# A gated MLP with slices of up and gate: the two sums accumulated in turns of three matmuls instead of one after the other

**Profiler page.** The page is one execution under the profiler, slowest core; times in us unless marked ns, Lnnn a source line. Parts: engine busy times, 40 slices in busy tenths (PEclk is TensorE's granted clock), DMA queues, the critical chain, the costliest instruction groups (busy, mean ns, idle before and its releaser), DMA issues.

```text
span 2737.4 us, 35338 instructions
## 1 busy us (share of the span) xinstructions
PE 2701.6 (99%) x12428; PEld 2234.0 (82%) x12428; DVE 1285.1 (47%) x1793; ACT 930.6 (34%) x1166; POOL 0.2 (0%) x4
## 2 busy tenths in 40 slices
PE   6999999999999999999999999999999999999999
PEld 5888888888888888888888888888888888999898
DVE  5444444444444443444444444434444344555565
ACT  3333323333333332333323333323333323333444
POOL 0000000000000000000000000000000000000000
PEclk9999999999999999999999999999999999999999
DMA  4323323323232333232333233333223323343454
GB/s 168 103 90 103 105 96 108 100 93 111 96 99 101 96 100 108 96 108 84 108 101 101 97 108 96 100 98 106 98 91 102 106 96 101 124 130 127 139 178 154
DMA packets 79086, 295.91 MB, mean 108 GB/s; under 512 B 8912, under 2 KB 9040, under 8 KB 78928
## 3 DMA queue, kind: packets, MB, share of 16 engines
q1 hardware_dynamic: 78912, 295.24, 33.1%
q10 hardware_dynamic: 144, 0.28, 0.0%
HBM read 261.93 MB, written 33.55 MB: 108 GB/s over the span
## 4 chain that ended last, share of the span: by engine, by line
PE 98%; DVE 1%; DMA 0%; issue 0%; ACT 0%; SPq 0%; DVEq 0%; ACTq 0%
PE y_ps L278 9%; PE y_ps L280 9%; PE y_ps L279 9%; PE up_ps L278 9%; PE gate_ps L278 9%; PE up_ps L280 9%; PE up_ps L279 9%; PE gate_ps L280 9%; PE gate_ps L279 9%; PE o_ps L280 5%; PE o_ps L278 5%; PE o_ps L279 5%; PE a_ps L278 1%; PE a_ps L279 1%; PE a_ps L280 1%
## 5 line engine op out<-in xcount | busy, mean ns | idle before, releaser
L375 ACT ACTIVATE w_hi<-w_raw 128x1536 fp32r<-128x1536 f32 x283 | 419.8, 1483 | 260.5 <-PE y_ps L280 258.3
L547 DVE TENSOR_TENSOR w_lo<-w_raw,w_hi 128x1536 fp32r<-128x1536 f32 x283 | 495.7, 1752 | 0.0
L621 DVE SCALAR_TENSOR_TENSOR hid<-gate_ps,w_bias,silu 128x512 f32<-128x512 f32 (+2 forms) x280 | 197.0, 704 | 602.2 <-PE gate_ps L280 602.2
L278 PE MATMUL up_ps<-x_hi,w_hi 128*128 128x512 f32 (+2 forms) x1120 | 420.9, 376 | 11.9 <-DVE x_lo L558 10.9
L278 PE MATMUL y_ps<-hid_hi,w_hi 128*128 128x512 f32 (+2 forms) x1120 | 420.0, 375 | 1.0 <-DVE hid_lo L627 1.0
L279 PE MATMUL up_ps<-x_lo,w_hi 128*128 128x512 f32 (+2 forms) x1120 | 420.3, 375 | 0.0
L280 PE MATMUL up_ps<-x_hi,w_lo 128*128 128x512 f32 (+2 forms) x1120 | 420.3, 375 | 0.0
L280 PE MATMUL y_ps<-hid_hi,w_lo 128*128 128x512 f32 (+2 forms) x1120 | 420.0, 375 | 0.0
L278 PE MATMUL gate_ps<-x_hi,w_hi 128*128 128x512 f32 (+2 forms) x1120 | 419.8, 375 | 0.1
L279 PE MATMUL y_ps<-hid_lo,w_hi 128*128 128x512 f32 (+2 forms) x1120 | 419.6, 375 | 0.0
L279 PE MATMUL gate_ps<-x_lo,w_hi 128*128 128x512 f32 (+2 forms) x1120 | 419.6, 375 | 0.0
(11 more groups left out here) (99 smaller groups left out, 2589.4 us busy)
## 6 DMA issues: line engine op xcount, KB each, us to landing
w_raw<-we_dram SPq DMA_DIRECT2D x285, 771.0 KB, 4.4
x_raw<-xt_dram SPq DMA_DIRECT2D x132, 256.5 KB
out<-o_sb SPq DMA_DIRECT2D x128, 256.0 KB, 4.8
l_raw<-l_dram SPq DMA_DIRECT2D x1, 1792.0 KB, 9.2
con_b<-con_b_dram ACTq DMA_DIRECT2D x1, 272.0 KB, 2.9
con_a<-con_a_dram SPq DMA_DIRECT2D x1, 129.0 KB, 2.8
cond_sb<-cond_dram SPq DMA_DIRECT2D x1, 8.0 KB, 3.1
```

The costliest lines, as they stand in the source:

```text
L278: nc.tensor.matmul(ps, left_hi, right_hi, start=start, stop=False)
L375: nc.scalar.activation(w_hi[:, n % RING, :], w_raw[:, n % 2, 0:BIAS], ACT.Copy).then_inc(w_hi_ok, 1)
L547: nc.vector.tensor_tensor(w_lo[:, n % RING, :], w_raw[:, n % 2, 0:BIAS], w_hi[:, n % RING, :], ALU.subtract).then_inc(w_ok, 1)
L621: nc.vector.scalar_tensor_tensor(out=hid[:, j % 2, 0:n * S], in0=gate_ps[:, 0:n * S], scalar=w_bias[:, j % RING, 1:2], in1=silu[:, j % 2, ...
```

**Timings so far.**

- time, median of 3: 2737.14 us (2737.01 to 2738.09)
- span of the profiled execution: 2737.4 us
- TensorE matmul busy: 2701.6 us (99%), 12428 matmuls
- weight load busy: 2234.0 us (82%)
- VectorE busy: 1285.1 us (47%)
- ScalarE busy: 930.6 us (34%)
- granted TensorE clock: nine tenths or more of full speed in each fortieth of the span
- share of TensorE in the chain that ended last: 98%
- longest wait of TensorE, once, for the first x_lo: 10.9 us
- one weight load: 0.188 us

**Computes.**

```python
expert = jnp.argmax(opcode_onehot, axis=-1)
wu, wg, wd = W_up[expert], W_gate[expert], W_down[expert]       # (1024,512), (1024,512), (512,1024) per batch
up = jnp.einsum('bsd,bhd->bsh', x, wu) + bu[:, None, :]
gate = jnp.einsum('bsd,bhd->bsh', x, wg) + bg[:, None, :]
hidden = jax.nn.silu(up) * gate
x = x + jnp.einsum('bsh,bdh->bsd', hidden, wd) + bd[:, None, :]
...
out = jnp.einsum('btc,oc->bto', x, W_base) + b_base
h = jnp.einsum('btc,erc->bter', x, As)
lora = jnp.einsum('bter,eor,be->bto', h, Bs, w)
x = x + out + lora * 2.0
```

**Patch.** Chunk by chunk, three matmuls go to the bank of up and then three to that of gate. The wait for the hid before (`hid_f_ok`) now stands after the first three matmuls of up. What is multiplied and summed, and the order within each sum, is the same; on the other engines nothing is edited.

```diff
@@ -279,15 +279,22 @@
                 nc.tensor.matmul(ps, left_hi, right_lo, start=False, stop=False)
                 return nc.tensor.matmul(ps, left_lo, right_hi, start=False, stop=stop)
 
-            def up_or_gate(ps, t, n, j, at, done):
+            def up_and_gate(t, n, j):
                 k = j % RING
                 for c in range(DC):
-                    if at == UP and j == 0:
+                    if j == 0:
                         pe.wait_ge(x_ok, DC * t + c + 1)
-                    w = slice(at + c * P, at + (c + 1) * P)
-                    ins = product(ps[:, 0:n * S], w_hi[:, k, w], w_lo[:, k, w], x_hi[:, c, 0:n * S], x_lo[:, c, 0:n * S],
-                                   c == 0, c == DC - 1)
-                ins.then_inc(done, 1)
+                    for ps, at, done in ((up_ps, UP, up_ok), (gate_ps, GATE, gate_ok)):
+                        if c == 0 and at == GATE:
+                            pe.wait_ge(hid_f_ok, NJ * t + j)
+                        w = slice(at + c * P, at + (c + 1) * P)
+                        hi, lo = w_hi[:, k, w], w_lo[:, k, w]
+                        xh, xl = x_hi[:, c, 0:n * S], x_lo[:, c, 0:n * S]
+                        nc.tensor.matmul(ps[:, 0:n * S], hi, xh, start=c == 0, stop=False)
+                        nc.tensor.matmul(ps[:, 0:n * S], hi, xl, start=False, stop=False)
+                        ins = nc.tensor.matmul(ps[:, 0:n * S], lo, xh, start=False, stop=c == DC - 1)
+                        if c == DC - 1:
+                            ins.then_inc(done, 1)
 
             def sums_free(n, t):
 
@@ -340,9 +347,7 @@
                 for j in range(NJ):
                     pe.wait_ge(w_ok, NJ * t + j + 1)
                     pe.wait_ge(silu_ok, NJ * t + j)
-                    up_or_gate(up_ps, t, n, j, UP, up_ok)
-                    pe.wait_ge(hid_f_ok, NJ * t + j)
-                    up_or_gate(gate_ps, t, n, j, GATE, gate_ok)
+                    up_and_gate(t, n, j)
                     if j >= 1:
                         down(t, n, j - 1, back)
```

**After the run.** Slower: a run takes 3.2% more time than it did.

The changed kernel takes 2824.57 us (2821.6 to 2827.1), 1.0319 times the 2737.07 us of the kernel before (95% interval 1.0304 to 1.0333): 87.5 us slower. The forecast was slower too, but 2805 us with a range up to 2820.

What follows compares the result with a forecast made beforehand. TensorE was taken to bound the kernel; added waits of 56 us in 26 full tiles, 11 us in six narrower ones and about 0.5 each in three without a previous tile sum to 68 us, giving 2805 us, range 2786 to 2820.

Steps and rivals of the forecast that it cites:

- TensorE bounds the kernel, and the other slices cover the shift: TensorE busy 2701.6 of 2737.4 us; in seven of eight slices a down of twelve matmuls (2.8 us) covers the later silu.
- What holds hid: the y work, not silu alone: Between slices 0 and 1, two y_hi and the last y_lo precede hid; PE waits about 0.25 us for silu, then for hid.
- 2748 us for a kernel where y_lo does not hold hid: Alternative case at the join of slices 0 and 1: only some 0.3 us lost per tile, time about 2748 us.
- The size of the stop: about 2.15 us in a full tile with a tile before it, 56 us in 26: Between slices 0 and 1, PE waits 2.0 us in all; about 0.2 more for weights and refill; 26 x 2.15 = 56 us.
- That a stop costs only its own length and a refill: At the join of slices 0 and 1, the sum priced 2.0 us of waiting and about 0.2 to load weights and refill.
- Turns between two banks cost nothing and bring nothing: Rival given little: alternating banks start 6720 matmuls 0.02 us closer, saving 134 us, time 2671 us; faster had chance 0.02.

**Why the prediction had the cause right and the time 20 us too low.**

The main cause of the 87.5 us is a stop of TensorE once a tile, between slices 0 and 1 (some 68 us), and behind about half of these stops a stretch of matmuls at the lower clock (some 19 us). Up of slice 0 now ends 9 matmuls later, so silu starts later; ScalarE makes the last two y_hi of the tile before (the high part of y, for the second layer) behind it, VectorE needs them for y_lo (the low part), which stands ahead of hid, and gate of slice 1 waits for hid 9 matmuls earlier in the order than before. With slices 0 and 1 alone put back to up and then gate, and the turns kept in the other six, the kernel took 2738.05 us, as the kernel before (ratio 1.000, 0.9991 to 1.001). With seven unused matmuls put into the wait, which stayed as long as in the changed kernel but was no longer idle, the kernel took 2805.8 us, 18.8 less than the changed one.

- **TensorE bounds the kernel, and the other slices cover the shift.** Right. There the twelve matmuls of down stand between a hid and the gate that needs it. Of 280 slices 33 wait for hid; with the two slices put back it was one.
- **What holds hid: the y work, not silu alone.** Right. With the two y_hi moved ahead of silu the wait for hid was there once in place of 33 times, and the time 2758.55 us. Silu alone costs about 21 of the 87.5 us, 0.50 us in a full tile; the forecast had named 2748 us for a kernel where y_lo does not hold hid, 10 us too few, as it put 0.3 us on a tile.
- **The size of the stop: about 2.15 us in a full tile with a tile before it, 56 us in 26.** Right: the distance from tile to tile grew from 84.00 to 86.15 us. With the narrower tiles the sum was 68 us. When seven unused matmuls filled the wait without shortening it, the kernel took 2805.8 us, 68.3 above the 2737.49 timed beside it. That the whole agrees so closely is in part luck: in the trace of that kernel the full tiles grew by 55.8 us, the narrower ones by 9.7 where about 12 were forecast, and the start by 1.1.
- **That a stop costs only its own length and a refill.** This is the step that failed. In 12 of the 26 full tiles the granted clock fell to half (1.2 of 2.4 GHz) 0.1 to 0.8 us after gate had gone on, and stayed there for 3.4 us; the matmuls then start every 0.426 us instead of 0.233, and the tile takes 87.69 us. The forecast's sum had nothing for this and gave no reason: 12 x 1.54 = 18.5 us in the traced execution. With the wait filled by unused matmuls none of the 26 stops had a fall behind it, and the kernel was 18.8 us faster. The 18.5 us are nearly all of the 19.6 us between 2805 and 2824.57, and what put the time above the range. In the tile whose fall began at 883.0 us, TensorE had run without a gap up to 879.5 us and then stopped twice, with starts 0.34 and 1.65 us later than usual. The trace of the kernel before had such a place behind its last full tile: after waits of 2.40 and 0.95 us for y_lo the granted clock was 0.50 for 6.7 us, from 2280.9 to 2287.6.
- **Turns between two banks cost nothing and bring nothing.** Right: the starts are 0.233 us apart with either order, and six of eight slices in turns left the distance from tile to tile at 84.00 us and the time as it was.

The Trainium skill, page "TensorE: Matmul & The Clock Gate", section "Wait — 56ns, not 53.3ns?", says that at the lower clock matmuls follow each other at the number of columns over 1.2 GHz, 426.7 ns for 512. The trace agrees: the seven distances between the starts from 883.07 to 886.05 are 0.426 us on average. By the same section of the Trainium skill it is 215.7 ns at the higher clock; here it is 0.233 us with fp32r, and the measurement decides.

What stays open is why 12 of the 26 stops are followed by the lower clock and 14 are not: to the hundredth of a microsecond the waits are the same (0.17 for silu and 1.47 to 1.49 for hid). The falls come in every second or third tile, never in two that follow each other. Behind the full tiles the trace after has the granted clock at 0.50 for 20.5 us in all, and the trace before for 10.2; what the difference cost was not taken apart. Nor was all of the 37.7 us by which the matmuls are busier: 18.5 are the lower clock in the full tiles, and with the two y_hi moved ahead of silu, where no lower clock shows up to the last full tile, they were still 9.9 us busier than before.

**What to carry to other kernels.**

When the order of the matmuls changes and their number doesn't, look for the place where fewer matmuls than usual stand between a result and its next reader; one join in eight slices gave the whole loss here, and follow the in-order queues of the other engines there, since what made hid late was other work queued between silu and hid. Price a stop of TensorE twice: its length (2.15 us), and, where its clock falls behind it, the matmuls at the lower level (1.54 us more in 12 of 26 tiles). If matmuls get busier while their number stays, 37.7 us here, compare the distance of their starts ahead of and behind a stop before looking for a cost of the instruction itself.

**What the hardware showed that was not expected.**

- Behind two gaps of 0.34 and 1.65 us the clock could fall: granted clock 0.50 for 3.4 us, 1.54 us lost, in 12 of 26 equal stops. The short stop for silu alone (0.50 us) brought no such fall in any full tile.
- Matmuls that nobody reads made the kernel faster: 224 of them in the waits, 2805.8 us against 2824.57.
- Taking turns between two open sums every three matmuls is free: in 6 of 8 slices, 2738.05 us against 2737.49.
